# Storing Q's parts once, repeating them in the load, with nine bias places, six stacks in turn and new order tables

## The diff under test

Q's parts are stored in one copy, and the load of a stack repeats them by a broadcast source; K's three loads become one. The key mask row is loaded with each stack, and TensorE's wait for both mask rows ahead of the attention is gone. Stacks have places for six steps in turn instead of a whole layer, so a load of step 6 or later waits for the scores of the step six before it. Nine bias places take the SBUF that this frees. The feed-forward bias b1 is added by a ScalarE pass, in place of its split on GpSimd and a second matmul. Weights of the second layer and of the experts are loaded later, `squares` shares `ctx_t`, and `centre(1)` moves from the work ahead of the attention into its dense items. The four tables are new; of them the first and the last row are shown.

```diff
-BIAS_HEADS = 6
+BIAS_HEADS = 9
+STACKS = 6
 PE_ORDER = (
-    "......sssssssTTTTsss..ssTTTTsssTTTTs",
+    "..ssss..ss...TTTsssTsssTTTTssssTT..TT",
...
-    "sssTTTTsssFCsTTTTsssCsCTTTTsssCssTTTTFTTTTCCCCF.............",
+    "ssCssTTTTFsssCTTTTsssCssTTTTsssCsTTTTCTTTTFCCCCF.............",
 DVE_ORDER = (
-    "............................m.....m.m.mr.m.m.m.r.m.m.mmmrmmmrm",
+    "......................mmm.r..mm..m...m.r..m.m.m.m.mr.m.m.mmr..",
...
-    "mmmrmmnmmrmmmmrmmmmmrnn...........",
+    "mmmmrnmmmrmmmmmrmmmmrnn...........",
 ACT_ORDER = (
-    ".............hEEEEhEEEhEEEEEhEEhEEh",
+    ".........h..EEE..EhEEEEhEEhEEEEEEh",
...
-    "EEEEhEEEEhcEEEhEEEEEc......",
+    "EEEEhEEEEhEEEEhcEEEEc..........",
 POOL_ORDER = (
-    "...pppppppp",
+    "..pppppppp",
...
-BEFORE = [..., ("keys", 0), ("centre", norm("ada", 1)), ("v", 0)]
-DENSE = [("variance", norm("ada", 1)), ...
+BEFORE = [..., ("keys", 0), ("v", 0)]
+DENSE = [("centre", norm("ada", 1)), ("variance", norm("ada", 1)), ...
...
-        q_stack = sb("q_stack", [KR, B * H, S], BF16)
-        k_stack = sb("k_stack", [KR, B * H, S], BF16)
+        q_stack = sb("q_stack", [KR, STACKS * G, S], BF16)
+        k_stack = sb("k_stack", [KR, STACKS * G, S], BF16)
+        key_mask = sb("key_mask", [2 * ROW, S], BF16)[:, :]
...
-        scratch_q = [nc.dram_tensor(f"scratch_q{b}", (2, PARTS, PARTS, P, S), BF16, kind="Internal").ap() for b in range(B)]
+        scratch_q = [nc.dram_tensor(f"scratch_q{b}", (2, PARTS, P, S), BF16, kind="Internal").ap() for b in range(B)]
...
-            "hid": lambda n: (act_ready, n + 1),
+            "hid": lambda n: (hid_based, n + 1),
...
-                        if s == 0:
-                            sp.dma_start(scratch_q[b][l, p].rearrange("j r n -> r j n"),
-                                         qk_parts[:, p, 0:1, :].to_broadcast([P, PARTS, S])).then_inc(parts_out, 16)
-                        else:
-                            sp.dma_start(scratch_k[b][l, p], qk_parts[:, p, 1, :]).then_inc(parts_out, 16)
+                        scratch = (scratch_q, scratch_k)[s]
+                        sp.dma_start(scratch[b][l, p], qk_parts[:, p, s, :]).then_inc(parts_out, 16)
...
             def load_stacks(step):
-                l, i = step // NI, step % NI
-                b = i // IB
-                h0 = (i % IB) * G
+                l, b, i = step // NI, step % NI // IB, step % STACKS
+                h0 = (step % IB) * G
                 heads = slice(i * G, (i + 1) * G)
-                src = scratch_q[b][l].rearrange("i j (d h) n -> (i j d) h n", h=H)
-                sp.dma_start(q_stack[0:KP, heads, :], src[:, h0:h0 + G, :]).then_inc(stacks_in[i], 16)
-                src = scratch_k[b][l].rearrange("j (d h) n -> (j d) h n", h=H)
+                if step >= STACKS:
+                    sp.wait_ge(scores_ready, TILES * (step - STACKS + 1))
                 for p in range(PARTS):
                     rows = slice(p * PARTS * HD, (p + 1) * PARTS * HD)
-                    sp.dma_start(k_stack[rows, heads, :], src[:, h0:h0 + G, :]).then_inc(stacks_in[i], 16)
+                    src = scratch_q[b][l, p:p + 1].rearrange("i (d h) n -> i d h n", h=H)[:, :, h0:h0 + G, :]
+                    sp.dma_start(q_stack[rows, heads, :], src.to_broadcast([PARTS, HD, G, S])).then_inc(stacks_in[i], 16)
+                src = scratch_k[b][l:l + 1].rearrange("a j (d h) n -> a (j d) h n", h=H)[:, :, h0:h0 + G, :]
+                sp.dma_start(k_stack[0:KP, heads, :], src.to_broadcast([PARTS, PARTS * HD, G, S])).then_inc(stacks_in[i], 16)
+                sp.dma_start(k_stack[KP:KR, heads, :],
+                             key_mask[ROW * b:ROW * b + 1, :].unsqueeze(1).to_broadcast([1, G, S])).then_inc(stacks_in[i], 16)
...
             store_parts(0)
             sp.wait_ge(key_step, 1)
-            for b in range(B):
-                sp.dma_start(k_stack[KP:KR, b * H:(b + 1) * H, :],
-                             key_mask[ROW * b:ROW * b + 1, :].unsqueeze(1).to_broadcast([1, H, S])).then_inc(key_rows_in, 16)
             sp.wait_ge(parts_out, 16 * 2 * PARTS)
             load_stacks(0)
             for n in range(3):
-                first_bias(BIAS_HEADS - 3 + n)
+                first_bias(3 + n)
                 load_stacks(1 + n)
+            for head in range(6, BIAS_HEADS):
+                first_bias(head)
             store_parts(1)
...
+            sp.wait_ge(scores_ready, IB * TILES)
             for b, e in enumerate(experts):
...
+            dense_weights(1)
             for k in range(B, BLOCKS):
                 store_parts(k)
                 sp.wait_ge(parts_out, 16 * 2 * PARTS * (k + 1))
-                sp.wait_ge(scores_ready, IB * TILES * (k - 1))
                 load_block(k)
...
+                        nc.scalar.activation(hidden[:, c, :], bank_of(("hid", n)), ACT.Identity, scale=1.0,
+                                             bias=b1[:, k // B, c:c + 1]).then_inc(hid_based, 1)
+                        yield
+                        act.wait_ge(hid_based, n + 1)
                         if c > 1:
                             act.wait_ge(act_ready, n - 1)
-                        nc.scalar.activation(gate[:, c % 2, :], bank_of(("hid", n)), ACT.Tanh, scale=0.851).then_inc(gate_ready, 1)
+                        nc.scalar.activation(gate[:, c % 2, :], hidden[:, c, :], ACT.Tanh, scale=0.851).then_inc(gate_ready, 1)
...
-                nc.tensor.matmul(bank, hid_bias[:, l, c * P:(c + 1) * P], ones_bf[:, :], start=True, stop=False)
-                nc.tensor.matmul(bank, w1[:, l, c * P:(c + 1) * P], y[:, :], start=False, stop=True).then_inc(hid_ready, 1)
+                nc.tensor.matmul(bank, w1[:, l, c * P:(c + 1) * P], y[:, :], start=True, stop=True).then_inc(hid_ready, 1)
...
             key_mask_sums()
-            centre(1)
             values(0)
...
-            pe.wait_ge(key_rows_in, 16 * (1 + B))
             with pe.If(by_query > 0):
```

More of the change, by code:

```diff
@@ L67 @@
 PE_ORDER = (
-    "......sssssssTTTTsss..ssTTTTsssTTTTs",
[L69 to L82, removed]
-    "sssTTTTsssFCsTTTTsssCsCTTTTsssCssTTTTFTTTTCCCCF.............",
+    "..ssss..ss...TTTsssTsssTTTTssssTT..TT",
+    "ssTTTTsssCssCTTTTsssCsTTTTsssCssTTTTF",
+    "ssssTTTTsssCssTTTTsssCssTTTTTTTTss",
+    "sCssCTTTTssssssTTTTsssCssCTTTTFss",
+    "sCsTTTTsssCssTTTTTTTTsssCssCTTTTFsssCsTTTT",
@@ new lines @@
+    "sssCssTTTTFsssC.TTT.TssT.TTsssCssC.TTTTTs.",
+    "ssCssT.....T.T.Tss.ssC....TTTTTTTTsssCssCss....FTT.TTs.",
+    "ssCT.TTTF.sssC.sCTTTT.sssCs...TTTsssCTsFsTTTTsTTTTCCCCF",
+    "ssss.ss.sTTT.Tss.sssT.TTTssss.....TT..T",
+    "sss.ss....TTTssTTTTTTsssCssCs....ssTT.TTTs",
+    "s.TTsssCssC.TTTT.TTTsss.TssCsC.TTTT...TTTsssCTTFCs",
+    "ssFsTTTTsssCssTTTTsssCsTTTTsssCs",
+    "sTTTTsssCssTTTTTTTTsssCssCsTTTTssFsCs",
+    "sCTTTTTTTTsssFCssC.TT.TTs.sssC.TTTTss.sCssTTTT.....F.s",
+    "s.ss.TTsTTsssCTTTTsssCsTTTTsssCsTTTTs",
@@ L84 @@
+    "ssCssTTTTFsssCTTTTsssCssTTTTsssCsTTTTCTTTTFCCCCF.............",
 )
 DVE_ORDER = (
-    "............................m.....m.m.mr.m.m.m.r.m.m.mmmrmmmrm",
[L88 to L101, removed]
-    "mmmrmmnmmrmmmmrmmmmmrnn...........",
+    "......................mmm.r..mm..m...m.r..m.m.m.m.mr.m.m.mmr..",
+    "mmmmrmmmrmmmmrmmmmmrn",
+    "mmmmrmmmmrmmmmrmmmmr",
+    "mmmrmmmmmrmmmmrmmnmrm",
+    "mmmmrmmmrmmmmmrnmmmmr",
+    "mmmmrmnmmmr.mm.mmrmmm.rm.",
+    "m..mmmr....mm.mmr.....mmmmrmmmr.n.m.",
+    "mm..nm.rmm.m.m.rmm..m...m.r.nmmmmrmn",
+    "mmmmrm.mmr.m.mmmmr.m..mmmr....",
@@ L103 @@
+    "mm.mmr...m..mmrmmmmmrm.mmr.m",
+    "m.mmmrmm...mmr.mmmmr.........mmnmrmn",
+    "mmmrmmmmmrmmmmrmmmmr",
+    "mmmmrmmmmrmmmmrmnmmmr",
+    "mmmnrmmm.mrm.mm.mmr.m..mmr..n.m.",
+    "mm.mmrmmmrmmmmrmmmmrm",
+    "mmmmrnmmmrmmmmmrmmmmrnn...........",
 )
 ACT_ORDER = (
-    ".............hEEEEhEEEhEEEEEhEEhEEh",
[L107 to L120, removed]
-    "EEEEhEEEEhcEEEhEEEEEc......",
+    ".........h..EEE..EhEEEEhEEhEEEEEEh",
+    "EEEEhEEEEhcEEEEhEEEEh",
+    "EEEEhhEEEEhEEEEEEEEhch",
+    "EEEEEEEEhEEEEhchEEEEh",
+    "EEEEEEEEhEEEEhcEEEEh.",
+    "EEEhE.EEEhEEEEEhcE...h...E..EEh",
@@ L122 @@
+    "EEEE.EEEEhEE.EEhcEEEE.h",
+    "EEEEh..EEE..cEhEEEEhEEEEc.h",
+    "EEE.EhEEEEh...h...EE..EhEEEEE.",
+    "EEEEhhEE.EEhEEEhcEEEE.Eh",
+    "EEEhEEEE..E..EEEEchEEEEh",
+    "EEEEhEEEEhEEEEhchEEEEh",
+    "EEEEEEEEhhcEEEEEEEEh.",
+    "EEEE.hEEEEhcEEEE........hEEEEh",
+    "EEEEhEEEEhEEEEhcEEEEh",
+    "EEEEhEEEEhEEEEhcEEEEc..........",
 )
 POOL_ORDER = (
-    "...pppppppp",
+    "..pppppppp",
     "pppppppp",
@@ L129 @@
     "pppppppp",
-    "ppppp.ppp",
-    "ppppp.ppp.",
+    "pppppppp.",
+    "pppppppp.",
+    "ppp.ppppp",
+    "pppp.pppp",
     "pppppppp",
-    "pppppp.pp",
-    "pppppp.pp",
-    "pp.pppppp",
+    "p.ppp.pppp",
     "pppppppp",
@@ L188 @@
 BEFORE = [("scalars", 0), ("centre", norm("ada", 0)), ("variance", norm("ada", 0)), ("cond", 0),
```

(77 more changed lines are left out.)

## The program it belongs to

```python
x = _ln(src) * (1.0 + scale) + shift
q, k, v = ...                                  # x @ W + b, 16 heads of 8
scores = q / sqrt(8) @ k.T + attention_bias    # masked keys: -inf
ctx = softmax(scores) @ v
x = x + (ctx @ Wo + bo)
h = _ln(x) * g2 + beta2
x = x + _gelu2(h @ W1 + b1) @ W2 + b2          # _gelu2(x) = x * sigmoid(1.702 x)
# layer L0, then expert layer L1, rotation L2, layer L3
```

## Where the time went without the edit

| what | value |
|---|---|
| median of 3 runs (lowest, highest) | 407.3 us (402.71, 407.74) |
| profiled execution, its time | 402.47 us |
| its span | 400.7 us |
| TensorE (PE) busy | 355.0 us, 89% |
| VectorE (DVE) busy | 288.4 us, 72% |
| ScalarE (ACT) busy | 229.6 us, 57% |
| GpSimd (POOL) busy | 150.0 us, 37% |
| moved by DMA | 88.39 MB, mean 221 GB/s |

### Its profile

How to read it: one execution, slowest core, us unless ns; L and a number is a source line. 1 busy time by engine, 2 the same in 40 slices (tenths; PEclk the granted TensorE clock), 3 DMA queues, 4 the chain that set the end, 5 groups by cost and what they waited for, 6 DMA issues and landing times.

```text
span 400.7 us, 6706 instructions
## 1 busy us (share of the span) xinstructions
PE 355.0 (89%) x2202; PEld 209.4 (52%) x2202; DVE 288.4 (72%) x1022; ACT 229.6 (57%) x396; POOL 150.0 (37%) x156
## 2 busy tenths in 40 slices
PE   4725689999999999999889999998999999999566
PEld 2314266565656655566546446665566545556132
DVE  2551799879798687599757774999888687895132
ACT  3410265867768653956737457767677664768201
POOL 2205245545454342264434322625546333452010
PEclk9985689999999999999999999999999999999959
DMA  5889999999999840366999631788999654700000
GB/s 164 324 268 240 222 292 303 288 303 336 381 379 308 303 186 1 119 226 235 317 270 244 247 105 62 267 311 280 276 300 334 255 204 164 279 7 0 0 0 28
DMA packets 27571, 88.39 MB, mean 221 GB/s; under 512 B 5064, under 2 KB 15886, under 8 KB 19344
## 3 DMA queue, kind: packets, MB, share of 16 engines
q10 hardware_dynamic: 8936, 61.08, 44.2%
q1 hardware_dynamic: 18600, 26.86, 23.1%
HBM read 81.04 MB, written 6.82 MB: 219 GB/s over the span
## 4 chain that ended last, share of the span: by engine, by line
PE 73%; issue 12%; DVE 6%; DMA 4%; ACT 2%; POOL 1%; SPq 0%; POOLq 0%; ACTq 0%; DVEq 0%
PE ring L843 25%; PE ctx_acc L854 13%; PE score L833 13%; PE ring L745 4%; PE ring L796 3%; PE ring L715 2%; PE ring L701 2%; PE ring L695 2%; DMA k_stack<-scratch_k 2%; PE ring L807 2%; PE ring L753 2%; PE ring L708 1%; PE ring L744 1%; DMA scratch_k<-work 1%; PE ring L862 1%
## 5 line engine op out<-in xcount | busy, mean ns | idle before, releaser
L539 POOL TENSOR_TENSOR bias<-row_max,bias 128x512 f32<-128x512 f32 x128 | 132.3, 1049 | 173.9 <-DVE row_max L1153 173.3
L1153 DVE CUSTOM_DVE_ANT_0 bias<-score,bias 128x512 f32<-128x512 f32 x256 | 166.4, 685 | 20.2 <-issue 18.6
L631 ACT ACTIVATE probs<-ring 128x512 f32<-128x512 f32 x256 | 135.2, 602 | 56.9 <-PE ring L843 54.3
L843 PEld LDWEIGHTS ring<-const,bias 128*128 128x128 f32 x1024 | 114.7, 143 | 35.7 <-issue 25.7
L843 PE MATMUL ring<-const,bias 128*128 128x128 f32 x1024 | 129.2, 276 | 4.2 <-ACT bias L623 3.7
L833 PE MATMUL score<-k_stack,q_stack 73*128 73x512 bf16 x256 | 79.1, 388 | 7.9 <-DVE row_max L1153 7.0
L854 PE MATMUL ctx_acc<-probs,v 128*9 128x512 f32 x512 | 65.6, 594 | 0.0
L623 ACT ACTIVATE bias<-bias,row_max 128x512 f32<-128x512 f32 x64 | 46.0, 721 | 28.0 <-DVE row_max L1153 27.9
L833 PEld LDWEIGHTS score<-k_stack,q_stack 73*128 73x128 bf16 x256 | 28.0, 115 | 51.4 <-DVE row_max L1153 42.9
L1160 DVE TENSOR_SCALAR bias<-bias,row_max 128x512 f32<-128x512 f32 x64 | 46.1, 720 | 0.9
L496 POOL TENSOR_TENSOR rstd<-rstd,minus_half 128x4 f32<-128x4 f32 x10 | 10.3, 1028 | 48.6 <-DVE rstd L961 48.5
(11 more groups left out here) (106 smaller groups left out, 243.3 us busy)
## 6 DMA issues: line engine op xcount, KB each, us to landing
bias<-in_bias_dram ACTq DMA_DIRECT2D x58, 1024.0 KB, 7.7
bias<-in_bias_dram SPq DMA_DIRECT2D x6, 1024.0 KB, 10.1
scratch_q<-work SPq DMA_DIRECT2D x12, 384.0 KB, 3.9
q_stack<-scratch_q SPq DMA_DIRECT2D x16, 288.0 KB
k_stack<-scratch_k SPq DMA_DIRECT2D x48, 96.0 KB
scratch_k<-work SPq DMA_DIRECT2D x12, 128.0 KB, 4.1
w<-in_L_cond_W_dram SPq DMA_DIRECT2D x4, 256.0 KB, 31.5
x<-in_x_t_dram SPq DMA_DIRECT2D x2, 256.0 KB, 2.9
```

The costliest lines, as they stand in the source:

```text
L539: nc.gpsimd.tensor_tensor(tile, top.to_broadcast([P, S]), tile, ALU.subtract).then_inc(shift_pool, 1)
L631: nc.scalar.activation(probs_of(step, j, c), bank_of(("turn", n)), ACT.Exp, scale=-1.0).then_inc(probs_ready, 1)
L843: mm = nc.tensor.transpose(bank[:, t * P:(t + 1) * P], bias[:, head % BIAS_HEADS, t, c * P:(c + 1) * P], ident)
L1153: nc.vector.tensor_tensor_reduce(bias[:, slot, t, :], score[:, m % BANKS, :], bias[:, slot, t, :], 1.0, LOWEST, ALU.add, ALU.max, row_max[ ...
```

## Forecast, written ahead of the run

The prediction took TensorE to bound the kernel from about 60 to 360 us. It summed 407.3 - 7 - 5 to about 395 us, a little less if shorter tables close more gaps: 394 us, range 386 to 403 us.

## On the chip

| | before | changed |
|---|---|---|
| median (lowest, highest), us | 407.5 (402.71, 408.74) | 469.9 (467.38, 473.19) |
| profiled execution: time, span, us | 402.47, 400.7 | 467.38, 465.6 |
| TensorE busy, us | 355.0 | 366.8 |
| moved by DMA, MB (mean GB/s) | 88.39 (221) | 85.25 (183) |

What follows compares the result with a forecast made beforehand.

Steps and rivals of the forecast that it cites:

- The smaller stores let the first stack land earlier.: Before the first scores: Q's stores shrink from 384 to 128 KB, letting the first stack land earlier; no separate gain given.
- Nine bias places and six stack places move transfers, not work, so they count nothing.: Bias and stack places: nine and six of them were taken to move transfers, not work, and given nothing in the sum.
- It ends slower if bias loads and stacks meet full DMA engines: 413 us.: 60 to 100 us: three extra early bias loads and waiting stacks make scores wait in several steps; chance of slower 0.06.
- TensorE is idle from 20 to 40 us because the attention hasn't begun, and the first score can come near 34 us in place of 43.76.: Before the attention: no mask-row wait, about 2.8 us off; only centre and variance stay ahead of the first scores.
- 7 us of this and 5 us of bias matmuls are won.: 7 of 10 us from the earlier first score; 5 us from twelve removed feed-forward bias matmuls where TensorE is the bound.
- the pass was counted as even: Last block: four removed matmuls (1.7 us) set against four new ScalarE passes of about 0.6 us, counted as even.

## Review

### Why the prediction was wrong

The main cause of the result, 469.9 us where 394 us were predicted, is the form of the stacks' loads. The change repeats a part by a broadcast whose 3 copies are the outermost dimension of the load, and such a load runs on three DMA engines in place of twelve. In the middle of the kernel one step's 576 KB then took 16.6 us in place of 8.7 us, with mostly 3 packets in flight at the end in place of up to 15 and the DMA engines half idle. With the old stores and loads put back into the changed kernel it took 410.3 us; with the single store and the new loads alone in the old kernel, 454.0 us; and with the 8 features outermost in every load (Q's copies second, K in three loads without repetition), eight engines a load, 419.1 us.

- *The smaller stores let the first stack land earlier.* This is the step that failed. The stores did end earlier, so that the first stack was issued at 24.48 us and not at 26.64, but it landed at 37.03 us and not at 33.06. The prediction weighed the stores and passed over the loads, whose bytes are the same and whose shape isn't: their new form stands in its sum at nothing, without a reason, and putting the old stores and loads back took 59.6 us off.
- *Nine bias places and six stack places move transfers, not work, so they count nothing.* With the old loads no cost of theirs shows: that kernel had both, took 410.3 us, and its head 6, the first of the three extra ones, landed 8.7 us before its use. But the first loads of these heads stand in SyncE's queue, and behind narrow loads head 6 came 18.9 us late. With six bias places the changed kernel took 459.6 us.
- *It ends slower if bias loads and stacks meet full DMA engines: 413 us.* The waits came, and the extra bias of head 6 was late between 70 and 89 us, but full engines weren't the reason. They were full until 80 us, yet thirteen of the sixteen shares of that bias had landed by 63.58 us, and with the old loads it was in time. TensorE's waits for stacks were longest after 240 us (6.9 and 8.7 us), where the DMA engines were busy for half the time. A full DMA row and a row at one half with a load on the chain are two different faults.
- *TensorE is idle from 20 to 40 us because the attention hasn't begun, and the first score can come near 34 us in place of 43.76.* The wait for the mask rows fell away as forecast: TensorE's first matmul behind it starts at 29.4 us in place of 32.3. The first score came at 37.08 us behind its stack, and with the old loads at 33.81 us (before, the first score matmul itself starts at 43.55 us).
- *7 us of this and 5 us of bias matmuls are won.* That failed as well, in a smaller way: with the old stores and loads put back the kernel isn't 12 us faster than the one before but if anything slower (medians 410.3 and 407.6 us, ratio 1.015, 1.001 to 1.029). The lead is there at the start and is gone at the seam between the layers. In the trace of that kernel the first row maximum is 9.7 us earlier than before, the transposition that opens the first dense block 4.9 us (126.9 against 131.8 us), the projection behind it, which waits for its weights, 3.3 us (130.5 against 133.8), and the last store of the second layer's first parts is 4.4 us later (195.6 against 191.2). That chain of dense work, from projection to stores, takes 65.1 us in place of 57.4. Its feed-forward part, with the additional ScalarE pass, runs from 144.0 to 153.3 us (9.3 us) where it ran from 145.1 to 152.8 (7.7 us), and the expert part takes 15.2 us in place of 12.3. It looks as if work taken off TensorE in the middle was put on a chain of dependent steps that the new layer waits for. In the last block, where the pass was counted as even, it was no loss: from the first hidden chunk to the last matmul 9.2 us against 10.4. How the rest of the 7.7 us divides among the tables, the pass and the later weights stays open, as none of them was tried alone.

A change of a load is read from its shape before its bytes: the profile's list of issues has loads of 96 KB and of 288 KB before and after, and nothing in those figures tells of the engines.

### What to carry to other kernels

When a DMA's source is repeated, or its pattern otherwise rewritten, look at which dimension is outermost, and put the long one there; moving Q's 3 copies one place inward and reading K in three loads, with the 8 features outermost in all, brought 469.9 us to 419.1 us with the same bytes. When a transfer is late while the DMA row is at one half, count the engines that its landing is signalled by, or its packets in flight, before looking for contention. And look at what stands behind a slow load in the same queue: here the weights of a projection, issued 85 us later than before, were waited for 17.1 us, and the stacks themselves 19.9 us. With the old stores and loads put back these weights were issued 24 us later than before, at 95.90 us, and waited for 1.7 us.

### What the hardware showed that was not expected

- Four loads of three engines each ran behind one another, not beside one another: in the last 2.5 us of one stack's load (576 KB, issued from 241.46 us on) 3 packets of that queue were in flight for 92% of the time and 5 at most, where four loads on different engines would have had some 12. The Trainium skill, page "DMA: Bandwidth & Descriptors", section "Why a DMA increments its semaphore by 16 and not by 1", states that these are the lowest-numbered engines each time; that fits, but no run here shows their numbers.
- A load on all sixteen engines waits for the few that narrow loads ahead of it in its queue keep busy. The 1 MB bias of head 6, the first of the three extra heads, is signalled by sixteen engines. Behind loads on three engines, thirteen signals came from 63.16 to 63.58 us and three from 88.77 to 89.23 us; behind loads on eight, eight came by 55.98 us and eight from 64.12 to 74.03 us; behind the old loads on twelve, four came by 47.11 us and twelve from 55.08 to 57.89 us. So the loads of a kernel used the same engines each time.
- A backlog stops the engine that issues. SyncE's issue of a 4 KB mask row took between 0.64 and 11.58 us. It happened in the kernel before as well, where the second layer's projection weights took 13.83 us to issue from 73.46 us on, but with all engines full (share 1.00 from 60 to 100 us) and behind the stacks; with three engines it came while the others had room (0.85 in the issue of 11.58 us, 0.60 in the one of 11.41 us), and among the stacks: with the old loads in the changed kernel four stacks went out in 11.2 us (84.65 to 95.86 us), with the new ones in 60.7 us (96.14 to 156.85 us).
- Loads with one dimension more took longer to issue: Q's load of 72 rows 0.36 us, a repeated one about 0.7 us, and one of K's parts with the features outermost, which repeats nothing, 0.64 us. So a step's stack needed 2.3 us of issue in the old form with the mask row and 4.8 us in seven loads with the features outermost.
